# Idle matmuls in two waits of TensorE, and two block ends that no longer wait for stores

### What is the reference?

```python
x = _layernorm(x + _L0_attn_ref(x, ...), axis=-1)
x = _layernorm(x + _L0_xattn_ref(x, ctx_1024, ctx_1024, fside_1xSxS2_0, ...), axis=-1)
x = _layernorm(x + _L0_ffn_ref(x, Wr, br, Wi, bi, Wg, bg, Wo, bo, gamma, beta), axis=-1)   # mixture of experts
x = _layernorm(x + _L1_attn_ref(x, w_qkv, w_out), axis=-1)                                 # self attention
x = _layernorm(x + _L1_xattn_ref(x, ctx_1024, ctx_1024, mask_BxS2_if1, ...), axis=-1)      # cross attention
x = _layernorm(x + _L1_ffn_ref(x, ...), axis=-1)
# both attentions of the second layer
scores = einsum('bhqd,bhkd->bhqk', q, k) * SCALE   # + causal bias, or masked keys
out = einsum('bhqk,bhkd->bqhd', softmax(scores), v)
```

### Which lines change?

Four things are done. A helper `spin` issues f32 matmuls of 512 columns whose result nobody reads: eight ahead of the first turn of the mixture of experts, and ten ahead of self attention's first turn. The first batch's rows in self attention are loaded by tile, with a semaphore for each, instead of by batch. The first blocks of self attention and of the second cross attention end without SyncE's wait for the stores and without GpSimd's drain; the wait stands in the second block instead, on GpSimd and ScalarE ahead of all their work there and on VectorE behind its first memset, and TensorE does not wait. In cross attention only group 0 is loaded in the first block, by GpSimd instead of SyncE, and groups 1 and 2 at the start of the second block.

```diff
@@ -89,6 +89,12 @@
                 self.statistics(dve, c, sum_ready, first)
             if c >= 1:
                 self.normalize(dve, c - 1, out)
+
+
+def spin(nc, bank, ident, x, n):
+
+    for _ in range(n):
+        nc.tensor.matmul(bank, ident, x, start=True, stop=True)
 
 
 def turn_group(nc, pe, src, ident, banks, c, normed, copied, turned):
@@ -1166,6 +1172,7 @@
                                   start=(j == 0 and i == 0), stop=(j == NF - 1 and i == 2))
                 last.then_inc(y2_ready, 1)
 
+            spin(nc, y_ps[0][:].rearrange("p a s -> p (a s)"), ident[:], XT[:, 0, 0:S], 8)
             turn(0)
             for s in range(TILES + 1):
                 if s < TILES:
@@ -1467,9 +1474,10 @@
 class HeadPlaces:
 
 
-    def __init__(self, ctx, nc, name, n_keys, extra, causal, qd, kd, mask_rows, consts, loaded):
-        self.first_loaded, self.loaded = loaded
-        slots = len(self.loaded)
+
+    def __init__(self, ctx, nc, name, n_keys, extra, causal, qd, kd, mask_rows, consts, loaded, early, stored):
+        self.loaded, self.early, self.stored = loaded, early, stored
+        slots = len(loaded)
         self.qd, self.kd, self.mask_rows, self.consts, self.slots, self.causal = qd, kd, mask_rows, consts, slots, causal
         self.R = STACK + extra
         self.KS = ctx.enter_context(nc.sbuf_tensor(f"{name}_KS", [P, slots, 2, n_keys], F16))
@@ -1485,9 +1493,14 @@
             sp.dma_start(self.KS[at:at + rows].rearrange("r s p n -> r (s p) n"), k_const).then_inc(self.consts_loaded, 16)
             sp.dma_start(self.QS[a * HALF + STACK:a * HALF + self.R].rearrange("r s p n -> r (s p) n"), q_const).then_inc(self.consts_loaded, 16)
 
-    def load_pair(self, eng, g, a, landed):
-
-        slot = g % self.slots
+    def all_stored(self, eng):
+
+        for sem, count in self.stored:
+            eng.wait_ge(sem, count)
+
+    def load_pair(self, eng, g, a):
+
+        slot, landed = g % self.slots, self.loaded[g % self.slots]
         for p in range(2):
             u = g * STRIPS + 2 * p + a
             for dst, src in ((self.KS, self.kd), (self.QS, self.qd)):
@@ -1616,9 +1629,10 @@
         return back * self.L + last // STRIPS + 1 if back >= 0 else 0
 
     def load(self, pool, g):
-        pool.wait_ge(self.scored, (g - self.slots + 1) * self.n_ops)
+        if g >= self.slots:
+            pool.wait_ge(self.scored, (g - self.slots + 1) * self.n_ops)
         for a in range(2):
-            self.places.load_pair(pool, g, a, self.places.loaded[g % self.slots])
+            self.places.load_pair(pool, g, a)
 
     def load_rows(self, sp, g):
         slot = g % self.slots
@@ -1640,10 +1654,8 @@
     def maxima_of(self, pe, n, m):
         g, i, p, qt, c = self.max_parts(m)
         slot = g % self.slots
-        if i == 0 and g < self.slots:
-            pe.wait_ge(self.places.first_loaded[slot], self.places.loads)
-        elif i == 0:
-            pe.wait_ge(self.places.loaded[slot], (self.turn_of(g) - 1) * self.places.loads)
+        if i == 0:
+            pe.wait_ge(self.places.loaded[slot], self.turn_of(g) * self.places.loads)
         if n >= 2:
             pe.wait_ge(self.read, n - 1)
         bank, k0 = self.max_ps[n % 2], c * (self.cw - 1)
@@ -1799,6 +1811,7 @@
 
     def vector(self, dve):
         self.nc.vector.memset(self.av_ps[:], 0.0).then_inc(self.av_cleared, 1)
+        self.places.all_stored(dve)
         n = 0
         for kind, k in self.walk():
             if kind in "MB":
@@ -1973,8 +1986,9 @@
 
         @block.gpsimd
         def _(pool):
+            heads.places.all_stored(pool)
             for g in range(GROUPS):
-                if g >= heads.slots:
+                if g >= heads.places.early:
                     heads.load(pool, g)
                 if beside is not None:
                     beside.beside(pool, g)
@@ -1985,6 +1999,7 @@
 
         @block.scalar
         def _(act):
+            heads.places.all_stored(act)
             heads.scalar(act)
 
         @block.vector
@@ -2000,7 +2015,9 @@
     V = ctx.enter_context(nc.sbuf_tensor("D_V", [P, TPB, UNITS * VW], F32))
     ident_half, ident_score = (ctx.enter_context(nc.sbuf_tensor(f"D_{n}", [P, P], F16)) for n in ("ident_half", "ident_score"))
     w, tri, share = carried.w, carried.tri, carried.share
-    places = HeadPlaces(ctx, nc, "Dh", S, CAUSAL, True, qd, kd, None, (dram["self_k_rows"], dram["self_q_rows"]), loaded)
+    stored = [ctx.enter_context(nc.semaphore(f"D_stored{n}")) for n in range(SPLIT_SLOTS)]
+    places = HeadPlaces(ctx, nc, "Dh", S, CAUSAL, True, qd, kd, None, (dram["self_k_rows"], dram["self_q_rows"]), loaded, 4,
+                        [(stored[n], 32 * B) for n in range(SPLIT_SLOTS)])
     with ExitStack() as own:
         sb = lambda n, s, dt=F32: own.enter_context(nc.sbuf_tensor(f"D_{n}", s, dt))
         sem = lambda n: own.enter_context(nc.semaphore(f"D_{n}"))
@@ -2016,20 +2033,23 @@
         ones_ready, cast_ready = sem("ones_ready"), sem("cast_ready")
         w_high_ready, w_low_ready, x_low_ready = sem("w_high_ready"), sem("w_low_ready"), sem("x_low_ready")
         y_loaded, mixed, sum_ready, turned, copied = sems("y_loaded", B), sem("mixed"), sem("sum_ready"), sem("turned"), sem("copied")
-        product, high_ready, low_ready, stored = (sems(n, SPLIT_SLOTS) for n in ("product", "high_ready", "low_ready", "stored"))
+        product, high_ready, low_ready = (sems(n, SPLIT_SLOTS) for n in ("product", "high_ready", "low_ready"))
+        first_loaded = sems("first_loaded", TPB)
         v_product, v_copied = sem("v_product"), sem("v_copied")
 
         items = [(which, hf) for hf in range(KD) for which in range(2)]
         factor = (0.25 * SCALE / W_SCALE, SCALE / W_SCALE)
         terms = [(k, a, x) for k in range(KD) for a, x in ((w_high, x_high), (w_high, x_low), (w_low, x_high))]
 
-        with nc.Block() as block:
+        with nc.Block(no_gpsimd_drain=True) as block:
             @block.sync
             def _(sp):
                 carried.all_scattered(sp)
-                for b in range(B):
-                    if b == 1:
-                        places.load_consts(sp)
+                for t in range(TPB):
+                    for k in range(2):
+                        sp.dma_start(Y[:, 0, k, t, :], carried.y_rows[(k * NT + t) * P:(k * NT + t + 1) * P]).then_inc(first_loaded[t], 16)
+                places.load_consts(sp)
+                for b in range(1, B):
                     for k in range(2):
                         rows = carried.y_rows[(k * NT + b * TPB) * P:(k * NT + (b + 1) * TPB) * P]
                         sp.dma_start(Y[:, b, k], rows.rearrange("(t p) d -> p t d", p=P)).then_inc(y_loaded[b], 16)
@@ -2040,8 +2060,6 @@
                         sp.wait_ge(low_ready[n], b + 1)
                         sp.dma_start(dst[both, u].rearrange("g u d s -> (u d) g s"), parts[:, n]).then_inc(stored[n], 16)
                         sp.dma_start(dst[again, u].rearrange("u d s -> (u d) s"), parts[:, n, 0, :]).then_inc(stored[n], 16)
-                for n in range(SPLIT_SLOTS):
-                    sp.wait_ge(stored[n], B * 32)
 
             @block.tensor
             def _(pe):
@@ -2068,8 +2086,9 @@
                         pe.wait_ge(x_low_ready, KD * b)
                     turn_group(nc, pe, X, ident[:], [x[:] for x in turn_ps], b, norm.normed, copied, turned)
 
+                pe.wait_ge(carried.w_loaded, 32)
+                spin(nc, turn_ps[0][:], ident[:], w[:, 0, 0:S], 10)
                 turn(0)
-                pe.wait_ge(carried.w_loaded, 32)
                 pe.wait_ge(w_low_ready, 1)
                 for b in range(B):
                     pe.wait_ge(x_low_ready, KD * (b + 1))
@@ -2115,7 +2134,7 @@
                     pool.wait_ge(stored[n], 32)
                 for g in range(places.slots):
                     for a in range(2):
-                        places.load_pair(pool, g, a, places.first_loaded[g])
+                        places.load_pair(pool, g, a)
                     if g == 0:
                         norm.inverse_deviation(pool, B - 1)
 
@@ -2124,8 +2143,11 @@
                 v = nc.vector
 
                 def mix(b, k):
-                    dve.wait_ge(y_loaded[b], 32)
+                    if b:
+                        dve.wait_ge(y_loaded[b], 32)
                     for t in range(b * TPB, (b + 1) * TPB):
+                        if b == 0 and k == 0:
+                            dve.wait_ge(first_loaded[t], 32)
                         if k == 1:
                             dve.wait_ge(mixed, t + 1)
                         v.scalar_tensor_tensor(X[:, t, :], Y[:, b, k, t % TPB, :], share[:, k, t:t + 1], X[:, t, :],
@@ -2200,7 +2222,9 @@
         items.insert(place, (b, None))
     ITEMS = len(items)
     key_at = [p for p, (_, c) in enumerate(items) if c is not None]
-    places = HeadPlaces(ctx, nc, "Eh", S2, 1, False, qd, kd, mask_rows, (dram["cross_k_rows"], dram["cross_q_rows"]), loaded)
```

(35 more changed lines are left out.)

### Where does the old version spend its time?

The page is one execution under the profiler, slowest core; times in us unless marked ns, Lnnn a source line. Parts: engine busy times, 40 slices in busy tenths (PEclk is TensorE's granted clock), DMA queues, the critical chain, the costliest instruction groups (busy, mean ns, idle before and its releaser), DMA issues. The chain is left out here.

```text
span 2075.4 us, 32764 instructions
## 1 busy us (share of the span) xinstructions
PE 1816.5 (88%) x12562; PEld 1036.4 (50%) x12562; DVE 1430.7 (69%) x2391; ACT 1063.3 (51%) x1706; POOL 694.4 (33%) x756
## 2 busy tenths in 40 slices
PE   8888888893999999947999989859999999998687
PEld 4676755672888888833333365512222222221455
DVE  1432358875577777766787558889999999992654
ACT  1111144451655655523666723317788888888242
POOL 0575287501344444423233013301432112110443
PEclk9999989996999999977899999959999999999789
DMA  5013177755566666434111037701221011000101
GB/s 176 24 62 122 46 280 260 256 193 225 210 237 255 265 261 245 180 117 130 25 32 33 9 132 216 204 25 57 56 75 33 18 32 33 17 17 1 51 1 41
DMA packets 107228, 241.61 MB, mean 116 GB/s; under 512 B 27133, under 2 KB 78433, under 8 KB 103085
## 3 DMA queue, kind: packets, MB, share of 16 engines
q1 hardware_dynamic: 81696, 201.90, 27.9%
q0 software_dynamic: 23264, 35.52, 6.2%
q10 hardware_dynamic: 2112, 2.10, 0.3%
HBM read 182.09 MB, written 56.79 MB: 115 GB/s over the span
## 5 line engine op out<-in xcount | busy, mean ns | idle before, releaser
L1767 DVE TENSOR_REDUCE Eh_maxima<-Eh_max 128x2 f32<-128x802 f32 x512 | 474.9, 988 | 19.5 <-PE Eh_max L1652 14.4
L1755 ACT ACTIVATE Eh_probs<-Eh_pair 128x1024 f32<-128x1024 f32 (+1 forms) x288 | 287.6, 998 | 117.2 <-PE Eh_pair L1691 117.2
L1152 PE MATMUL C_y<-C_x_high,C_W 128*128 128x256 f16 x1472 | 250.4, 274 | 1.5 <-DVE C_x_low L1389 1.5
L1652 PE MATMUL Eh_max<-Eh_KS,Eh_QS 49*128 49x401 f16 x1024 | 197.8, 357 | 53.0 <-DVE Eh_maxima L1767 39.5
L1714 PE MATMUL Eh_av_ps<-Eh_probs,E_V 128*17 128x512 f32 (+1 forms) x1664 | 224.0, 611 | 0.0
L1152 PE MATMUL C_y<-C_x_low,C_W 128*128 128x256 f16 x736 | 201.6, 274 | 0.0
L1767 DVE TENSOR_REDUCE Dh_maxima<-Dh_max 128x2 f32<-128x1024 f32 x128 | 152.1, 1222 | 44.0 <-PE Dh_max L1660 42.1
L1755 ACT ACTIVATE Eh_probs<-Eh_single 128x512 f32<-128x512 f32 x272 | 161.7, 594 | 18.8 <-PE Eh_single L1691 18.7
L1652 PEld LDWEIGHTS Eh_max<-Eh_KS,Eh_QS 49*128 49x128 f16 x1024 | 50.5, 94 | 241.5 <-DVE Eh_maxima L1767 197.7
L1494 POOL DMA_DIRECT2D Eh_KS<-E_kd x52 | 30.5, 587 | 370.3 <-PE Eh_pair L1691 370.2
L1152 PEld LDWEIGHTS C_y<-C_x_high,C_W 128*128 128x128 f16 x1472 | 144.5, 98 | 19.1 <-issue 1.9
(11 more groups left out here) (367 smaller groups left out, 3709.6 us busy)
## 6 DMA issues: line engine op xcount, KB each, us to landing
C_W<-w_split SPq DMA_DIRECT2D x23, 3072.0 KB, 11.0
w_split<-B_w_parts SPq DMA_DIRECT2D x24, 768.0 KB, 4.5
B_places<-in_w_experts_dram SPq DMA_DIRECT2D x18, 768.0 KB, 5.9
C_tail<-in_expert_tail_dram SPq DMA_DIRECT2D x23, 384.0 KB, 8.0
Eh_KS<-E_kd POOLq DMA_DIRECT2D x52, 150.1 KB, 3.3
A_QT<-in_w_experts_dram SPq DMA_DIRECT2D x8, 768.0 KB, 5.2
w_split<-A_QT SPq DMA_DIRECT2D x8, 768.0 KB, 6.8
early_ctxT<-in_ctxT_dram SPq DMA_DIRECT2D x6, 800.5 KB, 6.3
```

The source lines that it names most:

```text
L1152: last = mm(y_ps[n % Y_BANKS][:, i, :], W[:, u, a, at_w:at_w + P], x[:, s % 2, k, :], start=(q == 0), stop=(q == len(parts) - 1))
L1652: last = self.nc.tensor.matmul(bank[:, a, 0:self.cw], self.QS[r, slot, p, qt * P:(qt + 1) * P], self.KS[r, slot, p, k0:k0 + self.cw], star ...
L1755: self.nc.scalar.activation(dst, src, ACT.Exp, scale=1.0 / SCORE).then_inc(self.exp_done, 1)
L1767: self.nc.vector.tensor_reduce(self.maxima[:, g % 2, :, p * TPB + qt, c], self.max_ps[n % 2][:, :, 0:self.cw], AX_X, ALU.max).then_inc(sel ...
```

### What were the times without the change?

| what | value |
|---|---|
| median of 3 runs | 2070.65 us (2070.18 to 2081.69) |
| profiled execution, its own time | 2077.25 us |
| its span | 2075.4 us |
| mean granted clock of TensorE | 0.933 |
| TensorE busy | 1816.5 us (88%) |
| VectorE busy | 1430.7 us (69%) |
| ScalarE busy | 1063.3 us (51%) |
| GpSimd busy | 694.4 us (33%) |

### What did the forecast say?

The prediction took the touched parts as lying one behind another, each bounded by a chain through a border. Terms of 2.5 + 2 + 1 + 1.5 + 2 = 9 us gave 2061.5 us, range 2050 to 2070.

### Did it help?

The kernel needs nearly the same time, 0.4% less.

| what | before | after |
|---|---|---|
| median of 14 runs each | 2071.95 us (2064.66 to 2082.11) | 2066.68 us (2056.33 to 2070.98) |
| profiled execution, its own time | 2077.25 us | 2067.45 us |
| its span | 2075.4 us | 2065.3 us |
| mean granted clock of TensorE | 0.933 | 0.941 |

The ratio after to before is 0.996, with a 95% interval of 0.9942 to 0.9977: faster by 8.3 us of 2071.95, between 4.8 and 12.0 us. The two medians differ by 5.3 us; single runs of one kernel lie up to 17.5 us apart, and both figures are within the interval.

The account below looks back on a forecast made before the run.

Parts of the forecast that it names:

- self attention's border: Border from projection to heads in self attention: ending the block without waiting for stores saves about 1.5 of 6.7 us.
- the clock's term: Self attention: a faster TensorE clock gives perhaps 1 us, as VectorE bounds the stage from 920 us.
- a danger of 3 us for GpSimd's low parts: Slower case, 2077 us: descriptors for first cross loads delay GpSimd's low parts by 3 us; slower had chance 0.05.
- The spin ahead of the gathered rows: Mixture of experts' start: eight idle matmuls raise TensorE's clock, so turn and first products run fast, about 2.5 us.
- Loading the first batch by tile: Self attention's start: loads by tile let VectorE's mixing overlap the rows' arrival, about 2 us.
- The faster clock in self attention: Ten spins end before self attention's turn; VectorE bounds the stage from 920 us, so perhaps 1 us.
- The borders: From projection to heads: only the block's end behind the stores, with the barrier, is overlapped, 1.5 of 6.7, 2 of 9.9 us.
- TensorE's clock behind the first border: Behind the border the clock, 0.5, was expected to stay low, since the first maxima leave gaps.

### Why was the prediction right, and where its steps were wrong?

The forecast was 2061.5 us as 9 us of gain, within 1%. The kernel became faster by 8.3 us (4.8 to 12.0 us by the interval; the two medians differ by 5.3 us), so direction, class and size of the sum held. The sum was made of the wrong parts, though, and that it came so near is luck. Its largest real term was missing; of its five terms three came out smaller, one came out with the other sign, and one, self attention's border, came out larger. In the two traces the parts that it priced give 4.5 us together (1.9 - 0.7 + 2.7 + 0.6, the clock's term being within the second).

- **The main cause of the gain, which had no term: cross attention's projection, 7.2 us.** It took 119.80 us before and 112.61 us after. Before, SyncE issued 30 loads of the heads' first three groups between the projection's stores, in six groups of about 3.4 us each; stores were issued up to 5.6 us behind the work that they wait for, ScalarE waited for their buffers, and through its value copies TensorE and VectorE waited too. With the change, group 0 is loaded by GpSimd and the rest after the projection. With the 30 loads put back on SyncE and all else changed, the stretch takes 118.47 us and the kernel's ratio to the one before is 0.9992 (0.9971 to 1.0012): 5.9 of the 7.2 us are back, and no gain is left that is clear of the noise. With the same 30 loads on GpSimd it takes 113.18 us, ratio 0.997 (0.9951 to 0.9988). It is the place in SyncE's queue, and not the loads' traffic, that cost the time: with the loads on GpSimd the stores of key parts took as long to land (5.0 us as the median, 5.6 us before), but were issued 0.03 us behind the work that they wait for. The Trainium skill, page "DMA: Bandwidth & Descriptors", section "Issuing engines are not separate DMA queues", says that starting DMAs on several engines saves only the sequencer's time to initiate them, which is usually small relative to the DMA itself. The trace agrees on what is saved; each issue, 0.26 to 0.82 us, was shorter than a transfer here too, but five in a row were not small for the stores that others waited for and that stood behind them.
- **A part of these 7.2 us is TensorE's clock.** The waits for the value copies fell by 4.2 us (5.7 to 1.5); another 2.5 us are matmuls that ran faster (105.28 us busy before, 102.76 after), as the granted clock fell to 0.50 behind the waits before and stayed at 1.00 after. It fell with the loads put back on SyncE too, but also in one of the six kernels traced without them there, in which the stretch took 114.83 us. So that the waits brought the clock down is likely and not shown.
- **Step that failed: the diff's move of these loads was priced only as a cost.** The forecast saw the loads arrive on GpSimd, and named them as a danger of 3 us for GpSimd's low parts; it did not ask what SyncE's queue would no longer hold up. The danger did not come: with all 30 loads on GpSimd the stretch is only 0.6 us longer than with 10.
- **The spin ahead of the gathered rows, 2.5 us forecast: 1.9 us in the trace of the changed kernel, 0.8 to 1.0 us in others.** The granted clock was 1.00 when the rows came, as forecast. Without both spins the stage takes 391.82 us instead of 389.94. That the first products then run fast held in three of the six kernels traced with this spin; in the other three the clock fell to 0.50 about 1 us into them, and the stage took 390.91 to 391.02 us. Where it held, part of what the faster first tile won ended in a new wait, of 0.49 us in the changed kernel, for the second tile's rows.
- **Loading the first batch by tile, 2 us forecast: minus 0.7 us.** Mixing did start 2.9 us earlier (at 902.34 us, against 905.24 with two transfers put back and the same block start), but the turn waits for a normalization that VectorE runs only behind the second batch's first half, and the eight issues pushed that batch's loads 2.6 us back behind the block's start. With two transfers put back, the spin kept, the distance from the block's start to the first rest of the turned rows is 18.92 us instead of 19.71 (19.02 before). The forecast took the first batch for the bound and did not follow VectorE's order to the next load; the 3.3 us that it read as eight tiles are four tiles, each mixed in two operations.
- **The faster clock in self attention, 1 us forecast: 0.7 us at most.** The ten idle matmuls end 6.76 us ahead of the turn, the granted clock is at 0.50 again, and the turn takes 1.97 us as before; without them the first rest comes 0.2 to 0.7 us later than in the kernels that have them. With seventeen they end 0.80 us ahead, the turn takes 1.09 us and 1.1 us are won in the one trace of it; the size was right for a spin that lasts, and the step that failed was to count it for one that ends early.
- **The borders, 1.5 and 2 us forecast: 2.7 and 0.6 us.** With the waits and GpSimd's drain put back at both blocks' ends the borders take 6.78 and 9.29 us instead of 4.29 and 8.14. In both forms VectorE's first maximum comes behind the landing of the last stores. Before, it started 2.66 us behind it in self attention and 1.24 us in cross attention, after 0.23 and 0.22 us: what the block's end added is gone, and the landing itself stays. In cross attention the last store also landed 2.99 us behind the end of its issue after the change and 2.57 us before, which took 0.4 us of the gain away. Why the end cost more in self attention, and whether by the wait there or by the drain, was not separated.
- **TensorE's clock behind the first border, forecast to stay at 0.5: it did** (0.50 from 962 to 980 us), and the heads of self attention did not get shorter (233.97 us before, 234.75 after).

### What carries over to other kernels?

When a diff moves a transfer from one engine's queue to another, look first at what stood behind it in the old queue: a store whose buffer another engine waits for is on the path even if the load ahead of it is needed much later. Splitting a load so that work can start earlier pays only if the next load's issue does not slip into the path, so follow the consumer's program order to its next wait. Idle matmuls must last until just before the work they are for: ten that ended 6.76 us ahead gave 0.7 us at most, seventeen that ended 0.80 us ahead 1.1 us. Even behind the eight ahead of the gathered rows, which ended 1.4 to 1.7 us ahead, the clock fell again within the first products in three of six traces; so look at the clock behind the spin in more than one trace.

### What did the runs show of the hardware?

An issue on SyncE's queue took 0.26 to 0.82 us for the heads' loads, and eight loads of 128 KB took 3.65 us to issue, where two of 512 KB took 0.93 us: the transfers behind them in the queue were issued 2.6 us later for it. Idle f32 matmuls of 512 columns raised the granted clock from 0.50 to 1.00 within the spin (0.79 as the mean of 507 to 513 us, in a spin from 506.27 to 514.99); after 6.76 us without work it was at 0.50.

Single traces differ where nothing was changed: over the eight traces the code ahead of the first index of gathered rows, the same in all, took 499.5 to 507.1 us, and cross attention's heads 558.3 to 563.4 us. Cross attention's projection took 112.28 to 113.18 us in five of the six kernels without the heads' loads on SyncE, and 114.83 us in the one where the clock fell. So gains of one to three us are read here from distances within a stage, and whole times are compared only where a kernel has 12 runs or more; the other kernels have one trace each.
